# Attention scores as products on halves of TensorE's array, with other banks and a later inversion

**Profile.** How to read it: one execution, slowest core, us unless ns; L and a number is a source line. 1 busy time by engine, 2 the same in 40 slices (tenths; PEclk the granted TensorE clock), 3 DMA queues, 4 the chain that set the end, 5 groups by cost and what they waited for, 6 DMA issues and landing times. The chain is left out here.

```text
span 4511.9 us, 62752 instructions
## 1 busy us (share of the span) xinstructions
PE 4088.3 (91%) x21308; PEld 1452.7 (32%) x21308; DVE 3704.1 (82%) x4590; ACT 2942.3 (65%) x5590; POOL 548.7 (12%) x627
## 2 busy tenths in 40 slices
PE   7776668879999999999999999999999998599998
PEld 4544224512222223222223222222222222355555
DVE  7676785588888887888887888888888882799998
ACT  3443565637888886888886888887788885233333
POOL 1222333300000000000000000000000000233332
PEclk9888668969999999999999999999999999799999
DMA  3000003511212111111211111211121210000000
GB/s 114 1 0 0 0 0 126 187 44 49 55 52 54 50 53 44 55 50 54 54 52 43 55 50 54 55 52 49 46 55 53 55 43 22 24 15 14 14 14 15
DMA packets 260552, 205.64 MB, mean 46 GB/s; under 512 B 169259, under 2 KB 221233, under 8 KB 259252
## 3 DMA queue, kind: packets, MB, share of 16 engines
q1 hardware_dynamic: 260276, 202.16, 15.4%
HBM read 142.32 MB, written 59.24 MB: 45 GB/s over the span
## 5 line engine op out<-in xcount | busy, mean ns | idle before, releaser
L1241 DVE TENSOR_REDUCE a_halves<-ps 128x1 f32<-128x1024 f32 x2048 | 2415.3, 1218 | 308.6 <-PE ps L1351 304.5
L1328 ACT ACTIVATE a_prob<-ps 128x512 f32<-128x512 f32 x4096 | 2215.4, 599 | 557.3 <-PE ps L1375 557.2
L1375 PE MATMUL ps<-a_qs,a_ks 98*128 98x512 bf16 x4096 | 1263.3, 385 | 16.2 <-ACT a_prob L1328 5.9
L1393 PE MATMUL ps<-a_prob,a_vh 128*32 128x512 f32 x8192 | 1092.7, 605 | 0.7 <-ACT a_prob L1328 0.7
L1375 PEld LDWEIGHTS ps<-a_qs,a_ks 98*128 98x128 bf16 x4096 | 324.1, 97 | 1301.4 <-ACT a_prob L1328 936.9
L1351 PE MATMUL ps<-a_km,a_qm 48*128 48x512 bf16 x4096 | 666.8, 389 | 76.9 <-DVE a_halves L1241 50.9
L1730 PE MATMUL ps<-f_w_gu,f_xT 128*128 128x512 f32 (+1 forms) x768 | 331.1, 568 | 32.4 <-ACT f_xT L1557 32.4
L1351 PEld LDWEIGHTS ps<-a_km,a_qm 48*128 48x128 bf16 x4096 | 183.9, 93 | 455.3 <-issue 217.4
L1290 POOL CAST a_top_hi<-a_top 128x16 bf16<-128x16 f32 x64 | 12.6, 196 | 2510.8 <-DVE a_top L1244 2510.8
L1393 PEld LDWEIGHTS ps<-a_prob,a_vh 128*32 128x32 f32 x8192 | 161.2, 108 | 418.2 <-issue 415.6
L1576 ACT ACTIVATE f_hT<-ps 128x512 f32<-128x512 f32 x64 | 38.2, 597 | 284.1 <-PE ps L1741 284.1
(11 more groups left out here) (207 smaller groups left out, 3515.8 us busy)
## 6 DMA issues: line engine op xcount, KB each, us to landing
qk_parts<-p_parts SPq DMA_DIRECT2D x64, 384.0 KB, 2.9
a_qm<-qk_parts SPq DMA_DIRECT2D x128, 128.0 KB
a_km<-qk_parts SPq DMA_DIRECT2D x128, 128.0 KB
o_rows<-a_o_raw SPq DMA_DIRECT2D x64, 256.0 KB, 11.4
a_qs<-qk_parts SPq DMA_DIRECT2D x64, 192.0 KB
a_ks<-qk_parts SPq DMA_DIRECT2D x64, 192.0 KB
x<-in_L_attn_x SPq DMA_DIRECT2D x4, 2048.0 KB, 15.1
v_rows<-p_v SPq DMA_DIRECT2D x16, 512.0 KB, 3.8
```

What stands on the lines that cost most here:

```text
L1241: step_read.done(dve.tensor_reduce(halves[:, n % 2, index // 2, index % 2:index % 2 + 1], wide, AX_X, ALU.max))
L1328: units_out.done(act.activation(prob[:, g % 2, q, :], ps[:, u % S_BANKS, :], ACT.Exp, scale=0.25))
L1375: units_in.done(pe.matmul(ps[:, u % S_BANKS, :], ks[0:ROWS + 2, n % RING, t * P:(t + 1) * P], qs[0:ROWS + 2, n % RING, q * GN:(q + 1) * GN ...
L1393: ins = pe.matmul(ps[32 * q:32 * q + 32, 3, :], vh[:, n % 2, t, :], prob[:, t % 2, q, :], start=(t == 0), stop=(t == TB - 1))
```

**Starting point.**

| | us |
|---|---|
| median of 3 runs | 4505.35 (4488.69 to 4516.18) |
| the profiled execution, its own time | 4513.7 |
| its span | 4511.9 |
| TensorE (PE) busy | 4088.3 (91%) |
| VectorE (DVE) busy | 3704.1 (82%) |
| ScalarE (ACT) busy | 2942.3 (65%) |
| VectorE, reductions for the maximum (L1241), 2048 | 2415.3 |
| ScalarE, exponentials (L1328), 4096 | 2215.4 |
| TensorE, scores (L1375), 4096 | 1263.3 |
| TensorE, weighing of the values (L1393), 8192 records | 1092.7 |
| TensorE, products for the maximum (L1351), 4096 | 666.8 |

**Task.**

```python
q = split_heads(jnp.einsum('bgc,oc->bgo', x, Wq))   # 4 x 16 heads x 2048 x 16
k = split_heads(jnp.einsum('bgc,oc->bgo', x, Wk))
v = split_heads(jnp.einsum('bgc,oc->bgo', x, Wv))
attn = jnp.einsum('bhqd,bhkd->bhqk', q, k) * scale
attn = jax.nn.softmax(attn, axis=-1)
o = jnp.einsum('bhqk,bhkd->bhqd', attn, v)
o = o.transpose(0, 2, 1, 3).reshape(B, G, C)
out = jnp.einsum('bgc,oc->bgo', o, Wp) + bp
```

**Patch.** Each score product over 98 rows becomes two products that accumulate in one bank: part 0 over 48 rows, from the arrays `ka` and `qa` that also serve the maximum, part 1 over 50 rows (the remaining three pairs of parts and the two maximum rows) from `kb` and `qb`. All are stored twice, at rows 0 and 64. Scores 0 and 1 run side by side on the two halves, scores 2 and 3 each beside two products for the maximum. A maximum step has 512 columns instead of 1024 (64 steps a head, four in a slot) and three banks in turn instead of two pairs; scores have four banks instead of three. The denominators are inverted at key tile 12 instead of 4, outputs are fetched a head later, the normalisation and the output product follow later, the latter in steps of two tiles instead of four.

```diff
-    RING = 2
-    HALVES = 2 * TB
-    AHEAD = 14
-    PROLOGUE = HALVES + AHEAD
+    A_ROWS, B_ROWS = 3 * HD, 3 * HD + 2
+    A_RING, B_RING = 3, 2
+    PIECES = GB * TB
+    AHEAD = 28
+    PROLOGUE = PIECES + AHEAD
     TOP_AFTER = 3
-    S_BANKS = 3
-    PRODUCT_AT, PRODUCT_EVERY = 9, 3
-    STATS_AFTER = 2
+    S_BANKS, O_BANK, W_BANK, W_BANKS = 4, 4, 5, 3
+    PRODUCTS = TB // 2
+    INVERT_AT, PRODUCT_AT, PRODUCT_EVERY = 12, TB + 13, 1
+    STATS_AFTER = 1
...
         @block.sync
...
             for n in range(HEADS):
                 if n >= 1:
                     store_out(n - 1)
-                    load_out(n - 1)
-                if n + 3 < HEADS:
-                    load_max(n + 3)
+                    load_den(n - 1)
+                if n >= 2:
+                    load_out(n - 2)
                 if n + 1 < HEADS:
                     load_top(n + 1)
+                if n >= 1:
+                    store_den(n - 1)
+                if n + 3 < HEADS:
+                    load_a(n + 3)
                 if n + 2 < HEADS:
-                    load_scores(n + 2)
+                    load_b(n + 2)
                     load_v(n + 2)
...
         @block.vector
...
-                    step_read.done(dve.tensor_reduce(halves[:, n % 2, index // 2, index % 2:index % 2 + 1], wide, AX_X, ALU.max))
+                    step_read.done(dve.tensor_reduce(pieces[:, n % 2, index // GB, index % GB:index % GB + 1], bank, AX_X, ALU.max))
...
-                if g >= TB and g % TB == 4:
+                if g >= TB and g % TB == INVERT_AT:
                     invert(g // TB - 1)
...
         @block.tensor
...
-            def step(kind, n, index):
+            def step(kind, n, index, half=0):
                 c = NUMBER[kind, n, index]
-                slot = slots[c % 2]
-                if c >= 2:
-                    step_read.ready(pe, c - 2)
+                bank = ps[:, W_BANK + c % W_BANKS, :]
+                if c >= W_BANKS:
+                    step_read.ready(pe, c - W_BANKS)
                 if kind == "max":
...
-                    t, half = index // 2, index % 2
-                    for q in range(2):
-                        a, key = 64 * q, (2 * half + q) * GN
-                        ins = pe.matmul(slot[:, q, :], qm[a:a + MROWS, n % RING, t * P:(t + 1) * P],
-                                        km[a:a + MROWS, n % RING, key:key + GN], start=True, stop=True)
+                    rows = slice(half, half + A_ROWS)
+                    ins = pe.matmul(bank, qa[rows, r, t * P:(t + 1) * P], ka[rows, r, key:key + GN], start=True, stop=True)
...
-            def score(g, q):
+            def score(g, q, part, half):
...
-                units_in.done(pe.matmul(ps[:, u % S_BANKS, :], ks[0:ROWS + 2, n % RING, t * P:(t + 1) * P],
-                                        qs[0:ROWS + 2, n % RING, q * GN:(q + 1) * GN], start=True, stop=True))
+                if part == 0:
+                    free_bank(u)
+                    rows, r = slice(half, half + A_ROWS), n % A_RING
+                    pe.matmul(to, ka[rows, r, keys], qa[rows, r, tokens], start=True, stop=False)
+                else:
+                    rows, r = slice(half, half + B_ROWS), n % B_RING
...
+                    units_in.done(pe.matmul(to, kb[rows, r, keys], qb[rows, r, tokens], start=False, stop=True))
...
             for g in range(SLOTS):
-                steps = WIDE[g]
-                for one in steps[0:1]:
-                    step(*one)
+                beside = [one for one in WIDE[g] if one[0] == "max"]
                 if g + 1 < SLOTS:
-                    for q in range(GB - 1):
-                        score(g + 1, q)
+                    for part in range(2):
+                        score(g + 1, 0, part, 0)
+                        score(g + 1, 1, part, 64)
+                for part in range(2):
+                    if g + 1 < SLOTS:
+                        score(g + 1, 2, part, 0)
+                    for one in beside[part:part + 1]:
+                        step(*one, half=64)
                 weigh(g)
-                if g + 1 < SLOTS:
-                    score(g + 1, GB - 1)
                 for n in TURNS[g]:
                     turn(n)
-                for one in steps[1:]:
-                    step(*one)
+                for part in range(2):
+                    if g + 1 < SLOTS:
+                        score(g + 1, 3, part, 0)
+                    for one in beside[2 + part:3 + part]:
+                        step(*one, half=64)
+                for one in WIDE[g]:
+                    if one[0] != "max":
+                        step(*one)
```

More of the change, by code:

```diff
@@ L1062, in attention1 @@
     SLOTS = HEADS * TB
-    ROWS = 6 * HD
-    MROWS = 3 * HD
-    RING = 2
-    HALVES = 2 * TB
-    AHEAD = 14
-    PROLOGUE = HALVES + AHEAD
+    A_ROWS, B_ROWS = 3 * HD, 3 * HD + 2
[3 more added lines that the diff above has]
+    PROLOGUE = PIECES + AHEAD
     TOP_AFTER = 3
-    S_BANKS = 3
-    PRODUCT_AT, PRODUCT_EVERY = 9, 3
-    STATS_AFTER = 2
+    S_BANKS, O_BANK, W_BANK, W_BANKS = 4, 4, 5, 3
+    PRODUCTS = TB // 2
+    INVERT_AT, PRODUCT_AT, PRODUCT_EVERY = 12, TB + 13, 1
+    STATS_AFTER = 1
     def plan():
         wide, turns, stats = ([[] for _ in range(SLOTS)] for _ in range(3))
[L1079 to L1082, removed]
+        for k in range(PROLOGUE, HEADS * PIECES):
+            wide[(k - PROLOGUE) // GB].append(("max", k // PIECES, k % PIECES))
+            if k % PIECES == PIECES - 1:
+                turns[(k - PROLOGUE) // GB + TOP_AFTER].append(k // PIECES)
         for b in range(B - 1):
-            for j in range(GB):
+            for j in range(PRODUCTS):
                 at = (b + 1) * H * TB + PRODUCT_AT + PRODUCT_EVERY * j
                 wide[at].append(("product", b, j))
[L1087 to L1090, removed]
+                for i in range(2):
+                    stats[at + STATS_AFTER + i].append(b * TB + j * 2 + i)
+        first = [("max", k // PIECES, k % PIECES) for k in range(PROLOGUE)]
+        last = [("product", B - 1, j) for j in range(PRODUCTS)]
         return first, wide, turns, stats, last
@@ L1096, in attention1 @@
     for g in range(SLOTS):
-        UNITS += [("score", g + 1, q) for q in range(GB) if g + 1 < SLOTS] + [("turn", n, 0) for n in TURNS[g]]
+        ahead = [("score", g + 1, q) for q in range(GB) if g + 1 < SLOTS]
+        UNITS += ahead[0:3] + [("turn", n, 0) for n in TURNS[g]] + ahead[3:4]
     UNIT = {unit: u for u, unit in enumerate(UNITS)}
@@ L1106, in attention1 @@
         bp_row, bp3 = sb("bp_row", [3, D]), sb("bp3", [3, B, D], BF16)
[L1107 to L1110, removed]
+        qa = sb("qa", [P, A_RING, N], BF16)
+        ka = sb("ka", [P, A_RING, N], BF16)
+        qb = sb("qb", [P, B_RING, N], BF16)
+        kb = sb("kb", [P, B_RING, N], BF16)
         vh = sb("vh", [P, 2, TB, 32])
-        halves = sb("halves", [P, 2, TB, 2])
+        pieces = sb("pieces", [P, 2, TB, GB])
         top = sb("top", [P, TB])
@@ L1127, in attention1 @@
                              "var_ready", "std_ready"))
-        s_loaded = [sem(f"s_loaded{r}") for r in range(RING)]
-        m_loaded = [sem(f"m_loaded{r}") for r in range(RING)]
+        a_loaded = [sem(f"a_loaded{r}") for r in range(A_RING)]
+        b_loaded = [sem(f"b_loaded{r}") for r in range(B_RING)]
         v_loaded = [sem(f"v_loaded{r}") for r in range(2)]
@@ L1134, in attention1 @@
         ps = core.ps
-        slots = [ps[:, a:a + 2, :] for a in (4, 6)]
         LOADS = 2
-        S_LOAD, M_LOAD = 6 * 16, 8 * 16
+        A_LOAD, B_LOAD, TOP_LOAD = 8 * 16, 8 * 16, 4 * 16
         block = ctx.enter_context(nc.Block())
@@ L1151, in load_v, with load_a @@
                              ).then_inc(v_loaded[n % 2], 16)
[L1153 to L1156, removed]
+            def load_a(n):
+                r, done = n % A_RING, a_loaded[n % A_RING]
+                if n >= A_RING:
+                    units_in.ready(sp, UNIT["score", (n - A_RING) * TB + TB - 1, GB - 1])
                 q, k = part(0, n), part(1, n)
[L1158 to L1168, removed]
-                q, k = part(0, n), part(1, n)
[L1170 to L1174, removed]
+                for at in (0, 64):
+                    sp.dma_start(qa[at:at + 32, r, :], q[0:2]).then_inc(done, 16)
+                    sp.dma_start(qa[at + 32:at + 48, r, :], q[0]).then_inc(done, 16)
+                    sp.dma_start(ka[at:at + 32, r, :], k[0:1].broadcast_to([2, HD, N])).then_inc(done, 16)
+                    sp.dma_start(ka[at + 32:at + 48, r, :], k[1]).then_inc(done, 16)
@@ new lines, in load_b @@
+            def load_b(n):
+                r, done = n % B_RING, b_loaded[n % B_RING]
+                if n >= B_RING:
+                    units_in.ready(sp, UNIT["score", (n - B_RING) * TB + TB - 1, GB - 1])
+                q, k = part(0, n), part(1, n)
+                for at in (2, 66):
+                    sp.dma_start(qb[at:at + 48, r, :], q[0:3]).then_inc(done, 16)
```

(138 more changed lines are left out.)

**Effect.** New time over old: 0.9673, so faster.

The changed kernel takes 4360.4 us (median of 4 runs, 4345.3 to 4364.2) against 4505.9 us before: a ratio of 0.9673, 95% interval 0.9657 to 0.9689, or about 145 us less. The profiled execution took 4364.2 us, its span is 4362.4 us. The whole gain lies in the attention of layer 1: from the first exponential to the last it took 2834.2 us before (964.5 to 3798.7) and takes 2675.8 us now (968.7 to 3644.5). The stretch before it grew by 4.2 us and the stretch behind it by 4.7 us.

The account below looks back on a forecast made before the run. TensorE set the old pace; afterwards TensorE (about 2.4 us per slot) and VectorE (2.37) would be level. Per head 1.6 us plus about 0.5, some 2.1, make 134 us in 64 heads, less about 5: 4380 us, range 4290 to 4530.

Parts of the forecast that it names:

- The slot: Layer 1 attention, one key tile: 2.52 us instead of 2.62, 0.10 less, or 1.6 us per head.
- The turn: TensorE in a slot: each change between whole-array products and pairs on halves costs about 0.11 us.
- The denominators: VectorE's wait of 0.4 to 0.5 us per head goes with inversion at key tile 12, returning about 0.5 us.
- The first maxima: Start of layer 1 attention: 92 short reads for 46 long give back about 5 us.
- The other way: VectorE's short reads do not overlap, 0.70 us each; it sets 2.80 us per slot, kernel about 4660 us.

**Why the prediction was right.**

The forecast was 4380 us in 4290 to 4530, and the kernel took 4360.4. The main cause of the outcome is the one forecast: TensorE set the pace of a slot (the work for one tile of 128 keys, 1024 in all), and running the scores as pairs of half-array products, beside the maximum products, takes two turns off its path, a turn being a change between products over the whole array and products on its halves. With one tiny product over the whole array put between the pairs of the changed kernel, the slot went from 2.49 back to 2.63 us and the kernel from 4360 to 4474 us; the same product over 48 rows left it at 4360 us.

- The slot. Forecast: 2.52 us, 0.10 less than before, because TensorE would need about 2.4 us and VectorE 2.37 (four reads of 0.59 are 2.36), and three banks that fill unevenly around the weighing would keep them from meshing fully. That addition of some 0.12 us was a guess without a sum. Measured: 2.49 us, about 0.125 less (2.61 to 2.63 before), or some 128 us in 1024 slots. TensorE alone needs 2.41; VectorE's reads in a row, in the first maxima, add 0.598 us each, 2.39 for four. The mechanism was the one forecast, and it costs 0.08 us: once a slot a read waits for the first maximum product behind the weighing and adds 0.69 us, and the product that needs that read's bank comes 0.08 us late. When VectorE read 448 columns instead of 512, the slot fell to 2.43 us, by the shortening of one read and not of four.
- The turn. Forecast from the gaps between products: about 0.11 us. Measured: 0.43 us instead of 0.22 between two pairs with one turn each way and the tiny product between them, and 0.25 with the same product over 48 rows and no turn, so 0.09 to 0.1 each.
- The denominators. Forecast: 0.5 us per head back, from a head of 43.4 us, a little longer than the average of 43.25. Moved late in the kernel before, with the steps that depend on it, the inversion took that average to 42.78 us, 0.47 less, and the kernel down by 35 us. What the forecast did not see is that the changed kernel cannot do without it: the loads issued ahead of the store of a head's sum take 10.5 us of the queue (2483.79 to 2494.28 in its trace) where they took 4.5 (2528.95 to 2533.44 before), so the denominators come back later. With the inversion back at key tile 4, VectorE waited 8.9 us in the head that was read and the kernel took 4986 us. So the moved inversion is worth 626 us in the changed kernel, where the sum had 32.
- The banks. The sum held no term for them by themselves. Put into the kernel before alone, four score banks and three for the maximum brought 48 us, with the plain slot still at 2.61 us.
- The first maxima. Forecast: 5 us given back, though its own figures, 0.06 us of fixed time in each of 46 reads more, make 3. The first exponential starts 4.2 us later.
- The other way, reads that do not overlap and cost 0.70 us each, did not come: a read lasts 0.683 us, but in a row each adds 0.60, and only the one that waits for its product adds 0.69.

The forecast gain of 125 us was thus some 20 us short of the 145 measured: the slot term by about 26 us, less the 4 us by which the stretches around the attention gave back more than forecast. A head away from the batches' borders takes 2.5 us less than before, where the forecast had 2.1. The parts do not simply add: 48 us for the banks alone and 35 us for the inversion alone were measured in a kernel whose slot TensorE set, and both take away VectorE's wait for the denominators there (23.5 us outside the last two heads, 2.8 with the banks alone, none with the late inversion). The later fetch of outputs was not run by itself, nor was the output product in steps of two tiles, which came along with the banks. Whether a fourth bank for the maximum would bring the slot from 2.49 to nearer 2.41 us was not tried, since all eight banks are in use.

**What to carry to other kernels.**

Where TensorE sets the pace, read its order for changes of array shape, not only its products: a turn is seen as a weight load that starts together with its product instead of under the one before, and here two of them per slot were worth 114 us. When such a change makes one engine faster, work out at once what holds it next, and look for a chain through two engines as well as for a busy one: here TensorE alone would need 2.41 us and VectorE 2.39, and the slot is 2.49, since each waits once a slot for the other. An average of 0.624 us a read did not show that; the single reads, three of 0.60 and one of 0.69, did. A result that goes through DRAM and back should be waited for as late as its use allows, and its place worked out again when loads ahead of it in the queue are changed.

**What the runs showed of the hardware.**

A weight load hides under a running product on the same rows as long as the shape stays: in the changed kernel the load of a score's part 1 (50 rows) starts at 2500.95 us, under the product of part 0 (48 rows) on the same half that started at 2500.94. The Trainium skill ("TensorE: Matmul & The Clock Gate", section "The mechanism") says that a load overlaps products under way only when the row group differs, and in another sentence also when it goes to the background buffer; this trace shows the overlap on the same rows. It did not overlap when the product before covered the whole array and the next only half, or the reverse: with the tiny product over 128 rows between two pairs, its load started at 2500.76 us for a product at 2500.77, and the next half's at 2500.89 for a product at 2500.89.

In an idle time of 8.4 us on TensorE, with the inversion back at key tile 4, its granted clock fell from 1.00 to 0.50, that is from 2.4 to 1.2 GHz, and it was at 1.00 again in the stretch from 2549 us. A weighing took 1.93 us at the low clock instead of 1.06. The waits thus cost more than their length: about 1.5 us per head on top of some 9, of which 0.87 us were found in the slot behind the wait of one head.
